# Attention heads of eight numbers: splitting queries and keys into high and low rows by transfers in place of wider projections

### What is the reference?

```python
x = x + _L0_xattn_ref(_layernorm(x, axis=-1), ctx_1024, ...)      # stage 1
x = x + _L1_attn_ref(_layernorm(x, axis=-1), ...)                 # stage 3, causal, rotary
x = x + _L1_xattn_ref(_layernorm(x, axis=-1), ctx_1024, ...)      # stage 4
...
# stage 7, an attention with an added bias
scores = jnp.einsum('bhqd,bhkd->bhqk', q, k) * scaling
scores = scores + attention_bias[:, None, :, :]
attn = jax.nn.softmax(scores, axis=-1)
out = jnp.einsum('bhqk,bhkd->bhqd', attn, v)
```

### What does the change do?

Queries and keys are projected by one matmul of 128 columns of weight, into one bank. ScalarE writes the rounded high part and VectorE the low part of that bank into `split`. Transfers issued by SyncE copy the rows of `split` to the three places in `qst` and `kst` (`stack`), 12 of them for each batch, stage and operand; one more fills the unused rows of `qst` with zeros and, in four stages, one per batch sets the row of `kst` for the maximum to one (`unit_rows`). Rows of a head are now interleaved (row 4d+c), and the row for the maximum is 3. The rotary and per-head norm write their result once instead of three times. Context values and keys are made before the layer norm. The constant-data matmul in each `scores` step and `maxima` step is left out, and so are the six before the first `maxima` of the second batch and ten before the transposes of stage 3; the six before the first `maxima` of the first batch remain.

```diff
-def stack_columns(w):
-    out = np.zeros((w.shape[0], QUADS, PER, ROWS), w.dtype)
-    out[..., :3 * HD] = np.tile(w.reshape(w.shape[0], QUADS, PER, HD), (1, 1, 1, 3))
-    return out.reshape(w.shape[0], QUADS, P)
...
+    unit = np.zeros((PER, HD, P), f)
+    unit[:, 0] = 1.0
+    put(-1, "unit", unit.reshape(PER * HD, P))
...
-    put(9, "cross_9", stack_columns(head_blocks(i["L3_attn_W_cross"])))
+    put(9, "cross_9", head_blocks(i["L3_attn_W_cross"]))
...
-    steps = list(NORM)
     if cfg["cross"]:
-        steps += [("context",)]
-        if cfg.get("heads"):
-            steps += [("root", "k"), ("stack", "k", 0)]
-    elif cfg.get("heads"):
-        steps += [("values",)]
+        steps = [("values",)] + ([("tokens", "k"), ("root", "k")] if cfg.get("heads") else []) + [("project", "k")] + NORM
     else:
-        steps += [("values",), ("stack", "k", 0), ("stack", "k", 1)]
+        steps = NORM + [("values",)]
     if cfg.get("mixed"):
-        steps += [("mix",)]
-    if cfg.get("heads"):
-        steps += [("tokens", "q"), ("root", "q")]
-        if cfg["cross"]:
-            steps += [("stack", "q", 0), ("stack", "q", 1)]
-        else:
-            steps += [("tokens", "k"), ("stack", "q", 0), ("stack", "q", 1), ("root", "k"), ("stack", "k", 0),
-                      ("stack", "k", 1)]
+        steps += [("project", "k"), ("mix",), ("project", "q")]
+    elif not cfg.get("heads"):
+        steps += [("project", "q")]
+    elif cfg["cross"]:
+        steps += [("tokens", "q"), ("root", "q"), ("project", "q")]
     else:
-        steps += [("stack", "q", 0), ("stack", "q", 1)]
+        steps += [("tokens", "q"), ("root", "q"), ("tokens", "k"), ("project", "q"), ("root", "k"), ("project", "k")]
...
-        lopart = sb("lopart", [P, 2, 2, 512])
+        split = sb("split", [P, 2, 2, 512])
+        zeros = sb("zeros", [P, P])
...
+            def unit_rows(s):
+                sp.wait_ge(*x_new.at(*UNIT[s]))
+                for b in range(B):
+                    sp.dma_start(kst[AUG:P:4, b, :, :].rearrange("p g (a n) -> p (g a) n", n=P),
+                                 W["unit"][:, :].unsqueeze(1).to_broadcast([PER * HD, QUADS * SEQ // P, P]))\
+                        .then_inc(s_unit.sem, 16)
+            def stack(s, b, which):
+                dst = qst if which == "q" else kst
+                n = 0 if which == "q" else 1
+                w = SEQ if which == "q" or not ATTN[s]["cross"] else NCTX if ATTN[s].get("heads") else NCTXP
+                sp.wait_ge(*high_ready.at(s, b, which))
+                if which == "q":
+                    every = 4 if s == 1 else ROWS
+                    sp.dma_start(qst[AUG:P:every, b, :, :].rearrange("p g (a n) -> p (g a) n", n=P),
+                                 zeros[0:P // every, :].unsqueeze(1).to_broadcast([P // every, QUADS * SEQ // P, P]))\
+                        .then_inc(stacked[b, which].sem, 16)
+                for low_part in range(2):
+                    if low_part:
+                        sp.wait_ge(*low_ready.at(s, b, which))
+                    for c in range(3):
+                        if low_part == (c == 2 if which == "q" else c == 1):
+                            for g in range(QUADS):
+                                sp.dma_start(dst[c:P:4, b, g, 0:w], split[ROWS * g:ROWS * (g + 1), n, low_part, 0:w])\
+                                    .then_inc(stacked[b, which].sem, 16)
+            def stacks(stages):
+                for kind, s, b, step in order:
+                    if kind == "prepare" and step[0] == "project" and s in stages:
+                        if s in UNIT and b == 0 and step[1] == "k":
+                            unit_rows(s)
+                        stack(s, b, step[1])
...
+            if moe0:
+                sp.dma_start(ring0[:, 3, :, :], dram["stream0"][0]).then_inc(m0_load[3], 16)
+                load_pairs(0, range(3), True)
             if moe1:
                 load_expert(0, 0, True)
                 load_expert(1, 1, True)
+            stacks((1,))
+            if moe0:
+                load_pairs(0, range(3, 4), True)
+                with sp.Fori(1, PAIRS0 // 4) as i:
+                    load_pairs(i)
+            stacks((3, 4))
+            if moe1:
...
+                    if e == 2:
+                        stacks((7,))
...
+            stacks((9, 10))
...
-            def stack(s, b, which, gp):
-                slot = pairs.take(pe, stack_ready, (s, b, which, gp), ("stack", s, b, which, gp))
+            def project(s, b, which):
                 cfg = ATTN[s]
                 if cfg.get("heads"):
-                    if not cfg["cross"] and b == 0 and gp == 0:
-                        busy(PAIR[:, 2 * slot, :], 10)
                     pe.wait_ge(*tok_stacked.at(s, b, which))
-                    if cfg["cross"] and which == "k":
-                        for g in range(QUADS):
-                            last = tr(PAIR[:, 2 * slot, g * NCTXP:g * NCTXP + NCTX], tokst[0:NCTX, 0, col(g)],
-                                      ident[0:NCTX, 0:NCTX])
-                    else:
-                        for r in range(2):
-                            for t in range(TPB):
-                                last = tr(PAIR[:, 2 * slot + r, col(t)], tokst[:, t, col(2 * gp + r)], ident[:, :])
+                elif cfg.get("mixed") and which == "q":
+                    pe.wait_ge(*mixed_ready.at(s))
+                    pe.wait_ge(*qc_ready.at(s, b))
+                slot = banks.take(pe, low_ready, (s, b, which), ("project", s, b, which))
+                part = slice(0, D) if which == "q" else slice(D, 2 * D)
+                if cfg.get("heads") and cfg["cross"] and which == "k":
+                    last = tr(BANK[:, slot, 0:NCTX], tokst[0:NCTX, 0, part], ident[0:NCTX, 0:NCTX])
+                elif cfg.get("heads"):
+                    for t in range(TPB):
+                        last = tr(BANK[:, slot, col(t)], tokst[:, t, part], ident[:, :])
+                elif cfg.get("mixed") and which == "q":
+                    last = mm(BANK[:, slot, :], W[f"cross_{s}"][:, :], tq[:, b, :], start=True, stop=True)
+                elif cfg["cross"] and which == "k":
+                    last = mm(BANK[:, slot, 0:NCTXP], W[f"wk_{s}"][:, :], W["ctxT"][:, b, :], start=True, stop=True)
                 else:
-                    w, x = W[f"w{which}_{s}"], xnT[:, half(b)]
-                    if cfg.get("mixed") and which == "q":
-                        pe.wait_ge(*mixed_ready.at(s))
-                        pe.wait_ge(*qc_ready.at(s, b))
-                        w, x = W[f"cross_{s}"], tq[:, b, :]
-                    for r in range(2):
-                        last = mm(PAIR[:, 2 * slot + r, :], w[:, 2 * gp + r, :], x, start=True, stop=True)
-                last.then_inc(*proj_psum.tick(s, b, which, gp))
+                    last = mm(BANK[:, slot, :], W[f"w{which}_{s}"][:, :], xnT[:, half(b)], start=True, stop=True)
+                last.then_inc(*proj_psum.tick(s, b, which))
 
...
-                busy(PAIR[:, 2 * slot, :], 6 if first else 1)
+                if first and b == 0:
+                    busy(PAIR[:, 2 * slot, :], 6)
                 if first:
-                    pe.wait_ge(*stack_ready.at(s, b, "q", 1))
-                    pe.wait_ge(*(spread_ready.at(s, b) if cfg["cross"] else stack_ready.at(s, b, "k", 1)))
+                    pe.wait_ge(*stacked[b, "q"].at(s))
+                    pe.wait_ge(*stacked[b, "k"].at(s))
+                    if s in UNIT:
+                        pe.wait_ge(*s_unit.at(s))
+                    if cfg["cross"]:
+                        pe.wait_ge(*spread_ready.at(s, b))
                     if cfg.get("add"):
                         pe.wait_ge(*add_ready.at(s))
...
-                busy(PAIR[:, 2 * slot, :], 1)
                 if kb == 0 and jp == 0:
                     if cfg.get("sigmoid"):
-                        pe.wait_ge(*stack_ready.at(s, b, "q", 1))
-                        pe.wait_ge(*stack_ready.at(s, b, "k", 0))
+                        pe.wait_ge(*stacked[b, "q"].at(s))
+                        pe.wait_ge(*stacked[b, "k"].at(s))
                     else:
                         pe.wait_ge(*aug_ready.at(s, b, g))
...
-            def low_parts(s, b, which, gp):
-                n = len(lo_ready.made)
-                if n >= 2:
-                    act.wait_ge(*stack_ready.at(*list(lo_ready.made)[n - 2]))
-                act.wait_ge(*proj_psum.at(s, b, which, gp))
-                slot = pairs.of("stack", s, b, which, gp)
-                i = 0 if which == "q" else 1
-                scale = W["lorows"][:, i:i + 1]
-                bias = ATTN[s].get("bias") and not (s == 9 and which == "q")
-                if bias and (n == 0 or not any(k[0] == s for k in lo_ready.made)):
-                    act.wait_ge(*aside_ready.at(s, "blo"))
-                if ATTN[s]["cross"] and which == "k":
```

(156 more changed lines are left out.)

104 lines of the change are left out of this document (28 added, 76 removed).

### What does the profiler show before the change?

One profiled execution on the slowest core, in us unless ns is written; L12 is line 12 of the kernel. 1 busy time (PEld: TensorE's weight loads), 2 busy tenths in 40 slices (PEclk: granted clock), 3 DMA queues, 4 the chain that ended last, 5 costly groups with the idle time before them and its releaser, 6 DMA issues.

```text
span 1625.8 us, 20122 instructions
## 1 busy us (share of the span) xinstructions
PE 1376.8 (85%) x7422; PEld 871.3 (54%) x7422; DVE 705.8 (43%) x1703; ACT 495.1 (30%) x822; POOL 239.5 (15%) x269
## 2 busy tenths in 40 slices
PE   2589399997788997889999999778988799998868
PEld 2254277775344444448888888535547634343334
DVE  3543645556554443325444445345233354334131
ACT  0033122222232333324444444223311133313341
POOL 4100011110000000013555555400000100000000
PEclk9598799999666988769999999878979889855676
DMA  3000011111000000000111111300001000000000
GB/s 102 0 0 1 1 30 34 39 34 48 1 1 0 1 1 1 0 0 30 54 42 42 42 43 54 86 1 1 0 1 52 27 1 1 1 1 1 0 0 14
DMA packets 23375, 31.93 MB, mean 20 GB/s; under 512 B 6335, under 2 KB 18806, under 8 KB 23312
## 3 DMA queue, kind: packets, MB, share of 16 engines
q1 hardware_dynamic: 23312, 31.06, 6.4%
HBM read 30.53 MB, written 0.52 MB: 19 GB/s over the span
## 4 chain that ended last, share of the span: by engine, by line
PE 68%; DVE 14%; ACT 6%; issue 4%; DMA 4%; POOL 3%; SPq 1%; ACTq 0%; DVEq 0%; POOLq 0%
PE PAIR L899 11%; PE PAIR L646 6%; PE BANK L820 6%; PE PAIR L792 5%; PE BANK L990 4%; PE BANK L931 4%; DMA ring<-in_stream 3%; ACT probs L1171 3%; PE PAIR L706 3%; PE BANK L646 3%; PE PAIR L756 3%; DVE negmax L1537 2%; PE PAIR L803 2%; PE PAIR L798 2%; PE BANK L865 2%
## 5 line engine op out<-in xcount | busy, mean ns | idle before, releaser
L1171 ACT ACTIVATE probs<-PAIR 128x512 f32<-128x512 f32 (+4 forms) x386 | 269.4, 702 | 483.0 <-PE PAIR L798 170.4
L1537 DVE TENSOR_REDUCE negmax<-PAIR 128x8 f32<-128x616 f32 (+4 forms) x176 | 141.8, 817 | 189.2 <-PE PAIR L765 154.9
L646 PE MATMUL PAIR<-filler 128*128 128x512 bf16 x512 | 201.9, 436 | 20.6 <-ACT probs L1171 15.9
L899 PE MATMUL PAIR<-qst 128*128 128x512 f32 x388 | 169.8, 438 | 11.5 <-DVE combB L1937 4.6
L2167 POOL TENSOR_SCALAR vareps<-meanvar 128x4 f32<-128x4 f32 x24 | 5.5, 229 | 1010.5 <-DVE meanvar L1474 1010.5
L899 PE MATMUL PAIR<-kst,qst 128*128 128x512 f32 x388 | 153.7, 396 | 0.0
L899 PE MATMUL PAIR<-qst,kst 128*128 128x512 f32 x388 | 153.7, 396 | 0.0
L1961 DVE TENSOR_TENSOR probs<-probs,PAIR 128x512 f32<-128x512 f32 x128 | 87.9, 687 | 144.7 <-ACT probs L1171 140.8
L990 PEld LDWEIGHTS BANK<-ring,probs 128*128 128x128 f32 x1024 | 131.3, 191 | 26.6 <-DVE probs L1961 14.9
L990 PE MATMUL BANK<-ring,probs 128*128 128x128 f32 x1024 | 137.1, 277 | 9.4 <-ACT probs L1171 9.4
L646 PEld LDWEIGHTS PAIR<-filler 128*128 128x128 bf16 x512 | 53.9, 106 | 113.2 <-issue 47.5
(11 more groups left out here) (304 smaller groups left out, 1976.2 us busy)
## 6 DMA issues: line engine op xcount, KB each, us to landing
ring<-in_stream SPq DMA_DIRECT2D x16, 768.0 KB, 4.3
ring<-in_stream SPq DMA_DIRECT2D x33, 192.0 KB, 2.3
ring<-in_stream SPq DMA_DIRECT2D x8, 512.0 KB, 3.7
w_wk<-in_wk SPq DMA_DIRECT2D x4, 256.0 KB
gammarow<-in_gamma SPq DMA_DIRECT2D x16, 64.0 KB, 3.0
w_wq<-in_wq SPq DMA_DIRECT2D x3, 256.0 KB
X<-in_x SPq DMA_DIRECT2D x1, 512.0 KB, 4.1
out<-X SPq DMA_DIRECT2D x2, 256.0 KB, 2.3
```

What stands on the lines that cost most here:

```text
L646: mm(bank, filler[:, 0:P], filler[:, :], start=True, stop=True, skip_group_check=True)
L899: last = mm(dst, r32(left[i]), r32(right[j]), start=start and n == 0, stop=stop and n == 2, skip_group_check=True)
L1171: return nc.scalar.activation(out, in_, func, bias=bias, scale=scale)
L1537: V.tensor_reduce(dst, src, AX, ALU.max, negate=True).then_inc(*max_read.tick(s, b, *at))
```

### What were the times without the change?

| | before |
|---|---|
| median of three executions | 1627.37 us |
| the profiled execution, its own time | 1627.48 us |
| its span in the trace | 1625.8 us |
| mean granted TensorE clock | 0.849 of full speed |
| TensorE matmuls busy | 1376.8 us (85%) |
| VectorE busy | 705.8 us (43%) |
| ScalarE busy | 495.1 us (30%) |
| chain that ended last | TensorE 68%, VectorE 14%, ScalarE 6%, DMA 4% |
| stages with the six attentions, ten stretches of the trace together | 855 us, TensorE busy in 719.4 us of them |
| of those: constant-data matmuls (all of line 646 there) | 211.6 us, x540 |
| stretch 520 to 670 us (end of stage 3, stage 4) | granted clock 0.90, TensorE busy 133.2 of 150 us |
| stretch 1320 to 1440 us (stage 9) | granted clock 0.85, TensorE busy 114.0 of 120 us |

### What did the forecast say?

TensorE was taken to bound the attention stages: 94 us gained, less 20 us for transfers and 17 us for latency-bound steps, is 57 us, giving 1570 us, 8 times in 10 between 1490 and 1680 us; faster 0.68.

### What happened to the run time?

Change in run time: +3.0%.

The changed kernel took 1677.89 us, the median of four executions (1671.09 to 1682.55), against 1628.02 us of the kernel before in the same rounds: a ratio of 1.0302, 95% interval 1.0258 to 1.0346. It is slower by 3.0%. The profiled execution took 1674.63 us and spans 1672.8 us, 47.0 us more than before.

The account below looks back on a forecast made before the run.

Parts of the forecast that it names:

- the price of the transfers: First batch of each run of stages: waiting for up to 2.4 MB of queued transfers costs some 20 us in all.
- In later batches the transfers hide behind attention: Batches after the first of each run of attention stages: transfers overlap attention, with no cost entered in the sum.
- the gain, 94 us: Attention stages: TensorE's busy time falls from 719 to 625 us, with 450 us of full-clock work at a guessed clock of 0.72.
- the strongest way to the other side: Most of attention: without constant-data matmuls the clock falls to half, 450 us become about 850, kernel 1750 us; slower 0.27.
- The 17 us for steps bound by the latency of exponentials and maxima: Attention steps: some become bound by latency of ScalarE's exponentials and VectorE's maxima, taking 17 us off the gain.
- Three quarters of the projection matmuls: Query and key projections: some 60 of 80 matmuls go, with 72 of 96 transposes, saving roughly 35 us at full clock.
- The count of constant-data matmuls left out: About 398 of 512 go: 192 in score steps, 166 in maximum steps, 40 elsewhere; 86 us of full-clock work.

### Why was the prediction wrong?

The forecast was 1570 us; the changed kernel took 1677.89 us against 1628.02 us before. The time lies just inside the stated range of 1490 to 1680 us, but only because the range reached far above the kernel before: the direction, faster with a chance of 0.68, was wrong.

The main cause of the 3.0% loss is waiting for row transfers, because SyncE issues 12 or 13 of them for each operand and batch, one per 0.64 us. Most of it lies in the preparations, the stretches ahead of each of the four runs of attention stages (1; 3 and 4; 7; 9 and 10), where nothing else can be done meanwhile. They went from 110.8 to 155.0 us, 44.2 of the 47.0 us by which the profiled execution grew. With the same bytes moved by 3 transfers in place of 12 the preparations took 114.2 us and the whole kernel 1616.06 us, 61.8 us less than the change as made.

- The first step that failed was the price of the transfers. It was worked out from bytes: 2.4 MB at the rate of a 768 KB load in 4.3 us, 14 us for a run's first step, and 20 us in all once the shorter projections had paid some back. They are limited by issue: in twelve transfers of 64 KB the last is issued 6.9 us after the first and lands 2.1 us later, 9.0 us in all, and twelve of 9.8 KB take 6.9 us to issue as well. With the one `split` buffer of each operand the groups follow one another: first batch's keys, second batch's keys, then first batch's queries. The measured net cost was 13.4, 6.8, 12.3 and 11.7 us in the four preparations, 44.2 us where 20 us had been forecast. The Trainium skill, "DMA: Bandwidth & Descriptors", section "Issuing engines are not separate DMA queues", calls the sequencer's time to initiate a DMA usually small relative to the DMA itself. For one transfer the trace has 0.64 us against 2.1 us to land; but a group's issues add up and its landings overlap, so here the issues were 6.9 of 9.0 us.
- "In later batches the transfers hide behind attention" failed as well. In the attention steps, all that follows up to the end of a run, TensorE stood idle 5.6, 10.7, 8.2 and 8.2 us until such a group had landed, 32.7 us together, counted as nothing in the sum. With 3 transfers these waits were 13.5 us, 19.2 us less, and the attention steps were 19.2 us shorter. The 32.7 us are not all net, for the kernel before had other waits there: its idle times of 1.8 us or more in the attention steps add up to 38.9 us, none of them for a transfer, and those of the changed kernel to 59.8 us.
- The step with the largest error was the gain, 94 us, from TensorE's busy time falling from 719 to 625 us at a guessed clock of 0.72. Over preparations and attention steps together, nearly the same stretches, it fell from 723.4 to 680.8 us, 42.6 us. The work did go, even more than forecast: busy time weighted with each stretch's clock fell from 564 to 403 us, where 120 us less were forecast. But the mean clock over it fell from 0.78 to 0.59 and not to 0.72: from 0.76 to 0.55 in the steps of stages 3 and 4 and from 0.73 to 0.52 in those of 9 and 10. In the attention steps alone the weighted work fell by 131 us and the busy time by 22.2 us (641.3 to 619.1), and the waits took that back: 736.4 us in place of 731.4.
- The danger was named, as the strongest way to the other side, and priced at 1750 us. The clock did stand at half, 0.50, for 215.0 us on end in stages 3 and 4 and for 211.6 us in stage 9, but it only ate up most of the gain. The kernel before with just these matmuls left out shows it alone: clock 0.771 in place of 0.849, median 1635.68 us, 0.4% slower. Putting them back into the changed kernel gave 1680.74 us at a clock near 0.82, no gain on 1677.89: a higher clock alone doesn't pay when what raises it takes TensorE's time, and it does nothing for a stretch that waits for transfers.
- The 17 us for steps bound by the latency of exponentials and maxima did not show in the sum. TensorE's idle time in the attention steps, less the 32.7 us of waits for transfers, is 84.6 us, against 90.1 us before.
- Three quarters of the projection matmuls went, as forecast, but not three quarters of their time. One operand's projection of a batch took about 3.6 us as four matmuls at a clock of 0.90 to 1.00 before and takes 2.09 us as one at 0.50. TensorE is busy in 61.7 us of the four preparations in place of 82.1; the saving went unused, since the preparation had turned from TensorE to SyncE.
- The count of constant-data matmuls left out was short by ten: 408 and not 398, as those before the transposes of stage 3 are ten for the queries and ten for the keys. At 0.22 us each this is 2 us and changes nothing.

What stays open is the net worth of the constant-data matmuls once the transfers are few. The kernel with 3 transfers and these matmuls varied between 1595.73 and 1650.97 us with its clock, around the 1616.06 us of the one without them. That a second `split` buffer, or transfers issued by a second engine, would remove the waits that are left was not tested.

### What carries over to other kernels?

Price a group of small transfers by their number first: count those issued one after another by one engine on the path, times the issue interval in a trace (0.64 us here), and add the landing of the last; bytes come second. For twelve this gives 11 x 0.64 + 2.1 = 9.1 us against 9.0 measured, for three of 256 KB 2 x 0.64 + 2.5 = 3.8 us against 3.8. Rows can often be laid out so that one transfer of 128 rows does the work of four of 32. Before calling a transfer hidden, look at how long before its use its source is ready: here four groups inside the attention steps had to be waited for. Matmuls that only keep TensorE busy shouldn't be credited with their busy time when they are left out: here 173 us of them (201.9 us busy in the kernel before, 29.0 us in the same kernel without them) bought no time, as the clock fell over the same steps.

### What did the runs show of the hardware?

- TensorE can be busy nearly all the time and still be granted 1.2 GHz. In the changed kernel the granted clock stood at 0.50 (1.2 GHz) for 211.6 us on end, from the end of stage 9's preparation to the beginning of stage 10's steps, although TensorE was busy in 189.4 of them:

```profile
1355.60:1567.20 211.60, 189.42 (x903) 83.60 (x905) 74.67 (x125) 63.59 (x91) 1.27 (x2) 0.50 0.04 10
```

  The steps there are matmuls of 32 rows or 32 columns, masks added with 128 columns of bf16, and short float32 transposes; in stage 5, the experts with matmuls of 128 rows by 128 and 512 columns, the clock was 0.99 from 740 to 900 us, with TensorE busy in 154.4 of 160 us. What makes the difference wasn't tested. The Trainium skill, "TensorE: Matmul & The Clock Gate", section "What's actually happening", has activity release the throttle and lists the busy state with 2.4 GHz; this stretch doesn't bear out that a busy TensorE is enough.
- The clock differs from execution to execution of one kernel, and the time with it: the kernel before in 25 executions had a mean clock from 0.829 (1655.18 us) to 0.856 (1615.28 us), about 13.5 us for each hundredth by a straight line through them, with a correlation of -0.98. Differences under 1% between such kernels need many executions.
- The issue interval of a transfer is about the same for 9.8 KB, 64 KB and 256 KB: the chain of waits of the changed kernel has one each 0.64 us in stage 9 (64 KB) and in stage 7 (9.8 KB), the two of 256 KB that set the row of ones took 1.33 us together, and the three of 256 KB in the kernel with fewer transfers began 0.61 and 0.65 us apart.
